# Feed-forward part of a transformer layer: rows of two tiles in operations of 512 columns, hidden row padded to 768

**Profiler page.** One profiled execution on the slowest core, in us unless ns is written; L12 is line 12 of the kernel. 1 busy time (PEld: TensorE's weight loads), 2 busy tenths in 40 slices (PEclk: granted clock), 3 DMA queues, 4 the chain that ended last, 5 costly groups with the idle time before them and its releaser, 6 DMA issues. The chain is left out here.

```text
span 2286.1 us, 51430 instructions
## 1 busy us (share of the span) xinstructions
PE 2187.2 (96%) x20396; PEld 1133.6 (50%) x20396; DVE 1897.4 (83%) x3615; ACT 1394.6 (61%) x2624; POOL 675.3 (30%) x483
## 2 busy tenths in 40 slices
PE   7989999999999999999999999999999987999997
PEld 4514445544444444444545444444444445666665
DVE  6687888888888888888888888888888716999997
ACT  3406767767777667776666677767677663444442
POOL 5503333333333333333333333333333320111111
PEclk9958999999999999999999999999999999999999
DMA  5743433433333344433333332334333201111110
GB/s 162 192 108 92 134 96 97 102 96 92 96 96 96 111 108 108 117 91 96 101 98 96 101 96 87 96 107 121 91 111 97 81 15 44 46 46 46 46 46 21
DMA packets 275676, 210.55 MB, mean 92 GB/s; under 512 B 17154, under 2 KB 266628, under 8 KB 275332
## 3 DMA queue, kind: packets, MB, share of 16 engines
q1 hardware_dynamic: 274308, 203.34, 32.5%
q0 software_dynamic: 1152, 4.19, 0.7%
HBM read 113.35 MB, written 93.34 MB: 90 GB/s over the span
## 5 line engine op out<-in xcount | busy, mean ns | idle before, releaser
L1139 DVE TENSOR_REDUCE amax<-psA 128x1 f32<-128x512 f32 x2048 | 1297.4, 684 | 203.6 <-PE psA L845 190.5
L1089 ACT ACTIVATE probs<-psS 128x512 f32<-128x512 f32 x1792 | 943.1, 610 | 337.2 <-PE psS L943 332.8
L845 PE MATMUL psA<-keys,queries 96*128 96x512 bf16 x2048 | 737.9, 390 | 2.0 <-DVE amax L1139 2.0
L943 PE MATMUL psS<-queries,keys 102*128 102x512 bf16 (+7 forms) x2176 | 586.1, 342 | 1.0 <-issue 0.3
L863 PE MATMUL psC<-probs,vals 128*32 128x512 f32 (+7 forms) x4352 | 476.5, 525 | 3.6 <-ACT probs L1089 2.2
L798 POOL TENSOR_TENSOR band_probs<-band_probs,side 128x2048 f32<-128x2048 f32 x64 | 288.8, 4533 | 494.7 <-PE psC L955 494.7
L845 PEld LDWEIGHTS psA<-keys,queries 96*128 96x128 bf16 x2048 | 190.8, 98 | 336.8 <-DVE amax L1139 224.4
L943 PEld LDWEIGHTS psS<-queries,keys 102*128 102x128 bf16 (+1 forms) x2176 | 203.2, 98 | 213.7 <-ACT probs L1089 47.1
L1084 ACT ACTIVATE band_probs<-psS 128x512 f32<-128x512 f32 x256 | 153.4, 600 | 132.8 <-PE psS L932 132.5
L863 PEld LDWEIGHTS psC<-probs,vals 128*32 128x32 f32 (+1 forms) x4352 | 89.2, 102 | 196.7 <-ACT probs L1089 111.7
L1460 PE MATMUL psG<-w_gate_up_T,f_xqT 128*128 128x352 f32 x512 | 159.8, 466 | 0.9 <-ACT f_xqT L1514 0.9
(11 more groups left out here) (161 smaller groups left out, 2057.0 us busy)
## 6 DMA issues: line engine op xcount, KB each, us to landing
rel_skew<-rel_scores SPq DMA_DIRECT2D x32, 2048.0 KB, 9.1
rel_near<-rel_skew SPq DMA_DIRECT2D x64, 1024.0 KB, 7.9
keys<-k_ring SPq DMA_DIRECT2D x48, 256.0 KB, 5.8
queries<-q_parts SPq DMA_DIRECT2D x192, 64.0 KB, 2.4
ctx_d<-rden SPq DMA_DIRECT2D x32, 256.0 KB, 2.3
ctx_in<-ctx_d SPq DMA_DIRECT2D x32, 256.0 KB, 2.7
q_parts<-parts SPq DMA_DIRECT2D x16, 384.0 KB, 3.0
k_ring<-parts SPq DMA_DIRECT2D x12, 384.0 KB, 3.3
```

Of the source, the lines that this page charges most:

```text
L845: t.matmul(small("M", m, n), qs[0:NR, qb, h, u * P:(u + 1) * P], keys[0:NR, par, h, c0:c0 + NQ], start=True, stop=True).then_inc(small_rea ...
L943: ins = t.matmul(bank[:, o:o + k], keys[0:nr, par, h, c0:c0 + P], qs[0:nr, qb, h, q0:q0 + k], start=True, stop=True, skip_group_check=True)
L1089: ins = a.activation(probs[:, n % 4, half], src, ACT.Exp)
L1139: v.reduce_max(amax[:, pair, k:k + 1], small("M", m, n), AX.X).then_inc(small_taken, 1)
```

**Timings so far.**

- time, median of 3 runs: 2285.17 us (2282.55 to 2288.91)
- the profiled execution: own time, span: 2287.79 us, 2286.1 us
- granted TensorE clock, mean: 0.978
- TensorE, VectorE, ScalarE, GpSimd busy: 96%, 83%, 61%, 30%
- feed-forward, 2000 to 2060 us: TensorE, VectorE, ScalarE, GpSimd busy: 55.22, 55.92, 24.48, 6.93 us of 60
- first step of VectorE in the feed-forward part begins at: 1911.99 us

**Computes.**

```python
def fp4_quant_dequant(x):                       # blocks of 16 along the last dim
    xb = x.reshape(shape[:-1] + (shape[-1] // 16, 16))
    scale = maximum(max(abs(xb)) / 6.0, 1e-12)
    q = _GRID[searchsorted(_MID, abs(xb / scale))] * sign(xb) * scale
    return q.reshape(shape)
def fp4_linear(x, w):
    return einsum('bsk,nk->bsn', fp4_quant_dequant(x), fp4_quant_dequant(w))
def _L0_ffn_ref(x, w_gate, w_up, w_down):       # w_gate, w_up: (704, 256), w_down: (256, 704)
    h = silu(fp4_linear(x, w_gate)) * fp4_linear(x, w_up)
    return fp4_linear(h, w_down)
x = L0_attn_x                                   # (2, 2048, 256) float32
x = x + _L0_attn_ref(_layernorm(x), ...)        # 16 heads, relative positions clipped at 64
x = x + _L0_ffn_ref(_layernorm(x), w_gate, w_up, w_down)
```

**Modification.** The feed-forward steps are written out one by one in place of the loop. Loads, residual addition and rounding of the rows of 256 are done for two tiles at once, in operations of 512 columns; statistics and normalisation stay one operation a tile. The row work of a pair is spread over two steps. The hidden row of 704 is padded with zeros to 768, so that all six transposes and down matmuls are full and ScalarE copies the last two blocks in one operation. The output addition of tile n - 2 comes in step n, after the first hidden-row operation. The projection runs five tiles ahead in place of three, the pairs' buffers are larger, and some waits of GpSimd, ScalarE and VectorE are new or moved.

```diff
-        DVE_ORDER = "HXHXHXHXHHHXXHXXHXXXXXXXXHY"
-        def pipeline(eng, step):
-            step(0, 0, 3, False)
-            with eng.Fori(0, NT // 4 - 1) as i:
-                for r in range(1, 5):
-                    step(4 * i + r, r % 4, 3, True)
-            for n in range(NT - 3, NT):
-                step(n, n % 4, NT - 1 - n, True)
+        FIRST_X, LAST_X = 13, 6
+        ODD, EVEN = "HYXHXXHXXHXHHHHXXHXXHXXX", "HYXHXHXHXHXHXHHHH"
...
+            nc.gpsimd.memset(hq[:, :, FFN:HW], 0.0).then_inc(hq_zero, 1)
+            for n in range(NT):
+                pool.wait_ge(hs_ready, n + 1)
+                if n > 1:
+                    pool.wait_ge(hT_ready, n - 1)
...
+            def load(p):
+                k = p % 2
+                if p >= 2:
+                    wait_alone(sp, passed, x1_ready, p - 1)
+                sp.dma_start(cx[:, k].rearrange("p m g t -> p m (g t)"),
+                             dr.ctx[2 * p:2 * p + 2].rearrange("m p g t -> p m (g t)")).then_inc(c_in[k], 16)
...
+            def project(m):
+                p, half = divmod(m, 2)
+                pe.wait_ge(c_in[p % 2], 16 * (p // 2 + 1))
+                if p:
+                    pe.wait_ge(x1_ready, p)
                 for g in range(NG):
-                    ins = t.matmul(psO[:, 0:D], cx[:, k, g, :], wo[:, g, :], start=(g == 0), stop=(g == NG - 1))
+                    ins = t.matmul(psO[:, half * D:(half + 1) * D], cx[:, p % 2, half, g, :], wo[:, g, :], start=(g == 0), stop=(g == NG - 1),
+                                   skip_group_check=True)
...
+            project(0)
+            project(1)
+            project(2)
+            project(3)
+            turn_x(0)
+            gate_up(0)
+            turn_x(1)
+            project(4)
+            for n in range(NT):
+                if n + 1 < NT:
+                    gate_up(n + 1)
+                if n:
+                    down(n - 1)
+                if n + 5 < NT:
+                    project(n + 5)
+                if n + 2 < NT:
+                    turn_x(n + 2)
+                turn_h(n)
+            down(NT - 1)
...
-                a.copy(hqT[:, k, 4], psH[:, 1, 0:P])
-                a.copy(hqT[0:FLAST, k, 5], psH[0:FLAST, 1, P:2 * P]).then_inc(hT_copied, 1)
+                a.copy(hqT[:, k, 4:FT].rearrange("p c t -> p (c t)"), psH[:, 1, 0:2 * P]).then_inc(hT_copied, 1)
...
+            def x_ops(p):
+                k = p % 2
+                nb = 2 * D // QBLK
+                dve.wait_ge(r_in[k], 16 * (p // 2 + 1))
+                dve.wait_ge(o_ready, 2 * p + 2)
+                v.tensor_add(x1[:, p % 4], psO[:], xr[:, k]).then_inc(x1_ready, 1)
...
+                for half in range(2):
+                    cols = slice(half * D, (half + 1) * D)
+                    ch.mark(v.tensor_scalar(xn[:, cols], x1[:, p % 4, cols], mv[:, k, half, 0:1], sd[:, k, half, 1:2], ALU.subtract, ALU.mult))
+                    yield
                 ch.hold()
-                yield from fp4_ops(ch, xn[:, k], xsc[:, 0, 0:nb], xsc[:, 1, 0:nb], xtmp[:], xbits[:], nb)
+                yield from fp4_ops(ch, xn[:], xsc[:, 0], xsc[:, 1], xtmp[:], xbits[:], nb)
...
+            for _ in x_ops(0):
+                pass
+            rows = x_ops(1)
+            for _ in range(FIRST_X):
+                next(rows)
+            for n in range(NT):
+                hidden = h_ops(n)
+                if n % 2:
+                    rows = x_ops((n + 3) // 2) if (n + 3) // 2 < NP else None
+                for kind in ODD if n % 2 else EVEN:
+                    if kind == "H":
+                        next(hidden)
+                    elif kind == "Y":
+                        if n > 1:
+                            y_part(n - 2)
+                    elif rows is not None:
+                        next(rows)
+            for m in range(NT - 2, NT):
+                y_part(m)
...
             v.memset(wo[:], 0.0).then_inc(o_zero, 1)
+            v.memset(wd[FLAST:P, FT - 1, :], 0.0)
```

More of the change, by code:

```diff
@@ L1329, in ffn @@
     NT = B * S // P
+    HW = FT * P
     with ExitStack() as ctx:
@@ L1339, in ffn @@
         (passed, c_in, r_in, o_ready, x1_ready, var_ready, std_ready, x_dve, h_dve, xq_ready, xT_ready,
-         xT_copied, gu_ready, gu_taken, silu_ready, hs_ready, hq_ready, hT_ready, hT_copied, d_ready,
+         xT_copied, gu_ready, gu_taken, silu_ready, hs_ready, hq_zero, hq_ready, hT_ready, hT_copied, d_ready,
          y_ready, y_out) = semaphores(
@@ L1343, in ffn @@
             "passed c_in*2 r_in*2 o_ready x1_ready var_ready std_ready x_dve h_dve xq_ready xT_ready "
-            "xT_copied gu_ready gu_taken silu_ready hs_ready hq_ready hT_ready hT_copied d_ready "
+            "xT_copied gu_ready gu_taken silu_ready hs_ready hq_zero hq_ready hT_ready hT_copied d_ready "
             "y_ready y_out*2")
-        cx = sb("ctx_in", [P, 2, HG, P])
-        xr = sb("x_res", [P, 2, D])
-        x1 = sb("x1", [P, 4, D])
+        cx = sb("ctx_in", [P, 2, 2, HG, P])
+        xr = sb("x_res", [P, 2, 2 * D])
+        x1 = sb("x1", [P, 4, 2 * D])
         st = sb("f_st", [P, 2, 6])
[L1350 to L1354, removed]
+        mv = sb("f_mv", [P, 2, 2, 2])
+        sd = sb("f_sd", [P, 2, 2, 2])
+        xn = sb("f_xn", [P, 2 * D])
+        xtmp = sb("f_x_tmp", [P, 2 * D])
+        xbits = sb("f_x_bits", [P, 2 * D])
         tmp = sb("f_tmp", [P, FFN])
         bits = sb("f_bits", [P, FFN])
-        xsc = sb("f_x_scale", [P, 2, D // QBLK])
+        xsc = sb("f_x_scale", [P, 2, 2 * D // QBLK])
         hsc = sb("f_h_scale", [P, 2, FFN // QBLK])
         hin = sb("f_h_inv", [P, FFN // QBLK])
-        xq = sb("f_xq", [P, 2, D])
-        xqT = sb("f_xqT", [P, 2, 2, P])
+        xq = sb("f_xq", [P, 2, 2 * D])
+        xqT = sb("f_xqT", [P, 4, 2, P])
         sg = sb("f_silu", [P, 2, FFN])
         hs = sb("f_h_grid", [P, 2, FFN])
-        hq = sb("f_hq", [P, 2, FFN])
+        hq = sb("f_hq", [P, 2, HW])
         hqT = sb("f_hqT", [P, 2, FT, P])
         yo = sb("f_y", [P, 2, D])
-        psO = ctx.enter_context(nc.psum_tensor("psO", [P, NQ], F32))
+        psO = ctx.enter_context(nc.psum_tensor("psO", [P, 2 * D], F32))
         psD = ctx.enter_context(nc.psum_tensor("psD", [P, NQ], F32))
@@ L1373, in ffn @@
         of = out.rearrange("b s d -> (b s) d")
-        DVE_ORDER = "HXHXHXHXHHHXXHXXHXXXXXXXXHY"
-        def loads_of(m):
-            return (m // 2) * 16 + 16
-        def pipeline(eng, step):
-            step(0, 0, 3, False)
-            with eng.Fori(0, NT // 4 - 1) as i:
-                for r in range(1, 5):
-                    step(4 * i + r, r % 4, 3, True)
-            for n in range(NT - 3, NT):
-                step(n, n % 4, NT - 1 - n, True)
+        NP = NT // 2
+        FIRST_X, LAST_X = 13, 6
@@ L1394, in _ @@
+        ODD, EVEN = "HYXHXXHXXHXHHHHXXHXXHXXX", "HYXHXHXHXHXHXHHHH"
+        assert ODD.count("X") == FIRST_X and EVEN.count("X") == LAST_X and ODD.count("H") == EVEN.count("H") == 10
         @block.gpsimd
         def _(pool):
-            def scale_hidden(n, k):
+            nc.gpsimd.memset(hq[:, :, FFN:HW], 0.0).then_inc(hq_zero, 1)
+            for n in range(NT):
+                k = n % 2
                 pool.wait_ge(hs_ready, n + 1)
-                nc.gpsimd.tensor_tensor(hq[:, k].rearrange("p (b k) -> p b k", k=QBLK), hs[:, k].rearrange("p (b k) -> p b k", k=QBLK),
+                if n > 1:
+                    pool.wait_ge(hT_ready, n - 1)
+                nc.gpsimd.tensor_tensor(hq[:, k, 0:FFN].rearrange("p (b k) -> p b k", k=QBLK), hs[:, k].rearrange("p (b k) -> p b k", k=QBLK),
@@ L1400, in scale_hidden @@
                                         hsc[:, k, :, None].broadcast_to([P, FFN // QBLK, QBLK]), ALU.mult).then_inc(hq_ready, 1)
-            def step(n, r, left, some):
-                scale_hidden(n, r % 2)
-            pipeline(pool, step)
         @block.sync
         def _(sp):
[L1409 to L1429, removed]
+            def load(p):
[4 more added lines that the diff above has]
+                             dr.ctx[2 * p:2 * p + 2].rearrange("m p g t -> p m (g t)")).then_inc(c_in[k], 16)
+                sp.dma_start(xr[:, k].rearrange("p (m d) -> p m d", m=2),
+                             xf[2 * p * P:(2 * p + 2) * P, :].rearrange("(m p) d -> p m d", m=2)).then_inc(r_in[k], 16)
@@ L1430, in _, with store @@
+            def store(m):
+                wait_alone(sp, passed, y_ready, m + 1)
+                sp.dma_start(of[m * P:(m + 1) * P, :], yo[:, m % 2]).then_inc(y_out[m % 2], 16)
+            for p in range(4):
+                load(p)
+            for n in range(NT):
+                if n % 2 and (n + 7) // 2 < NP:
+                    load((n + 7) // 2)
+                if n >= 2:
+                    store(n - 2)
+            for m in range(NT - 2, NT):
+                store(m)
             for k in range(2):
-                sp.wait_ge(y_out[k], 16 * (NT // 2 + 1))
+                sp.wait_ge(y_out[k], 16 * (NT // 2))
```

(169 more changed lines are left out.)

**Forecast.** VectorE was taken to bound the feed-forward steps before and TensorE after; 27 us from 29 steps plus 6 at the end less 7 at the start gave 26 us, 2285 - 26 = 2259 us; predicted 2260 us, between 2250 and 2272.

**Outcome.** The kernel now needs 1.6% less time.

| | before | after |
|---|---|---|
| time, median | 2284.18 us (2282.55 to 2288.91, 4 runs) | 2249.41 us (2247.23 to 2251.05, 4 runs) |
| ratio, 95% interval | | 0.9844 [0.9825, 0.9862] |
| the profiled execution: own time, span | 2287.79, 2286.1 us | 2251.05, 2249.2 us |
| first hidden-row operation of VectorE begins | 1911.99 us | 1917.47 us |
| from there to that of tile 30 | 345.00 us | 304.93 us |

The kernel became 34.8 us faster. In the two profiled spans the start of the steps costs 5.5 us, the 30 steps save 40.1 us, and the end saves 2.3 us: together 36.9 us, the difference of the spans.

The account below looks back on a forecast made before the run.

Parts of the forecast that it names:

- the start: Before the first feed-forward step: two projections at 3.65 us each and a first row chain about 3.5 us longer, 7 us more.
- Which engine is the limit: Feed-forward steps: VectorE sets the pace before at 11.49 us a step, TensorE after, VectorE then needing about 10.1 us.
- The failed step: Feed-forward operands of TensorE: padding 704 to 768 takes no column from or to them and is priced at nothing.
- TensorE's 10.53 us: TensorE's work in one feed-forward step before the change, after which it waited 0.85 us for the scaled hidden row.
- steps of 10.55 us: Feed-forward steps after the change, with TensorE as the limit: 0.94 us less a step.
- the first 29 steps: Feed-forward steps, each 0.94 us shorter: 27 us saved over 29 steps.
- the last steps and the end: End of the feed-forward part, where no rows are left to prepare: some 6 us more saved.
- What an operation costs on VectorE: VectorE's row operations: 0.16 us each regardless of columns; thirteen fewer in two steps save about 2.1 us, 1.0 a step.
- the late output addition: VectorE's feed-forward step: the addition no longer follows the last hidden-row operation or holds the next step, some 0.3 us.

**Why the direction was right and the size too small.**

The main cause of the 34.8 us is that VectorE does the rows of two tiles in one operation, which took the limit of the feed-forward steps from VectorE to TensorE; and the padding, which shortened TensorE's own step by 0.4 us, is worth 7 to 9 us on top of it. With statistics and rounding put back to one tile at a time the kernel took 2270.7 us, some 20 us more than the changed kernel's 2249.4; with the padding put back it took 2259.8 us, and with nothing put back but the down matmul of 64 rows 2258.3 us. These amounts don't add up as shares, since each depends on which engine is the limit: the padding alone in the kernel before changed nothing (ratio 0.9995, from 0.9985 to 1.0004), and TensorE only waited longer for the hidden row, 1.35 us a step in place of 0.95.

- Which engine is the limit. The prediction said VectorE before and TensorE after. This was right. TensorE is busy for 59.92 of 60 us after the change and had waited 0.95 us a step on average before; VectorE now waits for it, 0.35 us in two steps.
- The failed step: "Padding 704 to 768 takes no column from or to TensorE's operands and I price it at nothing." No column changed, but the weight load of 64 rows among loads of 128 had cost two waits of 0.33 us a step, and after them the matmuls came 0.4 us late in all. The prediction took TensorE's 10.53 us as fixed and forecast steps of 10.55 us. Without the padding the changed kernel's step is 10.56 us, as forecast; with the padding it is 10.17 us, and the time 2249.4 us, 0.6 us under the range. The line of the weight load that shows the wait was in the trace of the kernel before. It had not cost anything there, for TensorE waited anyway; once the change made TensorE the limit, it cost.
- Where the terms cancelled. That the kernel without the padding took 2259.8 us, the forecast of 2260 us almost exactly, is partly luck. In its profile the first 29 steps save 29.6 us where 27 were forecast, the last steps and the end 3.6 us where 6 were, and the start costs 2.8 us where 7 were: 30.3 us in all, while the medians of the two kernels differ by 26.2 us.
- What these waits are. The trace shows 0.33 us before the first load with 64 rows and 0.33 us before the first with 128 again, and none once all have 128. The Trainium skill, "TensorEngine Tiling (Array Packing)", Key Properties, says that changing the tiling mode drains TensorE; two waits of 0.33 us, one at each change of the number of rows, would fit that. Whether the array is switched to another mode there is not shown by a run, so what the waits are stays open; that the 64 rows bring them is shown.
- What an operation costs on VectorE. The prediction put 0.16 us on each of 13 operations saved in two steps and forecast that VectorE could do a step in 10.1 us. The residual addition 512 columns wide took 0.69 us where two of 256 had taken 0.42 each, 0.15 us saved, as forecast, and 12 operations fewer made VectorE's two steps 1.7 us shorter, 0.14 us each. VectorE's pace itself can't be read after the change since it waits for TensorE; with 0.35 us of waiting in 20.33 us it is at most (20.33 - 0.35) / 2 = 9.99 us.
- The output addition and the loop. The prediction gave the late output addition 0.3 us a step and the written-out steps nothing. With rows of one tile, where VectorE is the limit, the late addition measured 0.12 us a step in the middle (6.3 us in all, with the first and last steps), and the kernel with neither wide statistics and rounding nor a late addition was still 8.8 us faster than before (ratio 0.9965, from 0.9953 to 0.9978). How much of that is the written-out steps was not tried alone. Part of the gaps that the prediction read as the price of the addition's waits were there only in the loop. It did not change the sum, as TensorE would have been the limit with either reading.
- The start and the end. Seven microseconds more were forecast for the start and 5.5 were measured: two projections took 5.29 us together and not 2 x 3.65. The 5.5 us aren't exact: with the same start, three of the experiments' profiles show between 2.8 and 6.2 us. The first 29 steps were forecast to save 27 us and saved 38.6; with the padding put back they saved 29.6, so 9.0 of the 11.6 us between forecast and measurement are the padding's. The last steps and the end were forecast to save 6 us and saved 3.7; no run tried why.

**What to carry to other kernels.**

Before a change moves the limit to another engine, price that engine's step anew from its own rows, the weight loads' too: waits that cost nothing while it was idle are the first that can be won, or that will count, afterwards. A contraction of 64 rows among contractions of 128 cost 0.4 us here, and filling it up with zeros cost nothing. And an edit that measures as nothing by itself, like the padding, can be worth 7 to 9 us together with the one that moves the limit.

**What the runs showed of the hardware.**

The same two operations of VectorE stood further apart in the hardware loop than written out, with the same waits between them. From the start of the last hidden-row operation to that of the output addition it was 1.08 us in three of the loop's four steps and 0.91 us in written-out steps, and at the end of a loop's turn VectorE lost a further 0.47 us (0.93 in place of 0.46 us before the next step). The kernel before shows both by itself: in its own first step behind the loop it is 0.92 and 0.46 us.

One small operation of VectorE became long where it met GpSimd. In the changed kernel's timeline:

```profile
2059.76 1.39 POOL L1391 TENSOR_TENSOR f_hq<-f_h_grid,f_h_scale 128x704 f32<-128x704 f32 x1 [8.27 <-DVE f_h_grid L1627]
2059.80 0.35 DVE L1554 RECIPROCAL f_x_scale<-f_x_scale 128x32 f32<-128x32 f32 x1
...
2060.19 0.99 DVE L1557 TENSOR_SCALAR f_x_scale<-f_x_scale 128x32 f32<-128x32 f32 x1
```

The multiplication of 32 values takes 0.99 us here and in every later pair of steps, and 0.18 us at the same line for the first two pairs, where GpSimd is idle. It ends at 2061.18 us, as GpSimd's operation does at 2061.15. The reciprocal beside it, in the same 1.39 us, takes 0.35 us, as it does with GpSimd idle. The Trainium skill, "GPSIMD Engine Reference", Specifications, says that GpSimd shares its SBUF interfaces with VectorE, with contention for VectorE's operations in a 2-port performance mode or with two inputs in SBUF. The trace agrees as far as this operation of 0.99 us ends with GpSimd's; in which mode it ran is not shown, and no run moved it away. It costs 0.8 us of VectorE in two steps, which should cost the kernel nothing as long as TensorE is the limit.
